# First stage of a four-layer graph network on eight cores: weight splits on three engines, another tile order, and late tiles inside the first head steps

**Profile.** One profiled execution on the slowest core, in us unless ns is written; L12 is line 12 of the kernel. 1 busy time (PEld: TensorE's weight loads), 2 busy tenths in 40 slices (PEclk: granted clock), 3 DMA queues, 4 the chain that ended last, 5 costly groups with the idle time before them and its releaser, 6 DMA issues.

```text
span 457.8 us, 9657 instructions; the slowest of 8 cores (455.3 to 457.8 us)
## 1 busy us (share of the span) xinstructions
PE 433.1 (95%) x3792; PEld 383.7 (84%) x3792; DVE 353.0 (77%) x721; ACT 278.6 (61%) x480; POOL 112.4 (25%) x193
## 2 busy tenths in 40 slices
PE   8788899999999989999999999999999999999995
PEld 7676678878878878698988998889998899988995
DVE  5767899899899996866675878557766778857776
ACT  3327999899899788643537565434454645546552
POOL 2120630220220110230000576304450045400443
PEclk9999999999999999999999999999999999999999
DMA  6699601101108501251124220500000000000001
GB/s 170 172 216 196 146 0 49 47 2 48 47 3 242 141 3 34 93 185 53 40 57 162 93 93 5 134 2 1 0 1 0 2 1 1 0 1 2 24 24 46
DMA packets 18829, 29.08 MB, mean 64 GB/s; under 512 B 3544, under 2 KB 13152, under 8 KB 18784
## 3 DMA queue, kind: packets, MB, share of 16 engines
q1 hardware_dynamic: 18768, 28.46, 22.8%
q10 hardware_dynamic: 16, 0.00, 0.0%
HBM read 21.11 MB, written 1.05 MB: 48 GB/s over the span
## 4 chain that ended last, share of the span: by engine, by line
PE 68%; DVE 14%; ACT 9%; issue 4%; DMA 3%; POOL 2%; SPq 0%; DVEq 0%; ACTq 0%
PE heads_ps_t L1662 7%; PE heads_ps_o L1676 6%; PE att_ps_t L500 5%; PE att_ps_o L404 4%; PE att_ps_o L405 4%; PE att_ps_o L406 4%; PE att_ps_s L404 4%; PE att_ps_s L405 4%; PE att_ps_s L406 4%; PE heads_ps_s L1636 4%; DVE heads_score L1750 3%; ACT heads_prob L1573 3%; DMA q_stack<-mask 1%; DVE dir_y L985 1%; DMA proj_w_raw<-L_gnn_wk 1%
## 5 line engine op out<-in xcount | busy, mean ns | idle before, releaser
L1750 DVE CUSTOM_DVE_ANT_0 heads_score<-heads_ps_s,bias_bias 128x1024 f32<-128x1024 f32 x64 | 77.7, 1216 | 10.4 <-PE heads_ps_s L1636 10.4
L1573 ACT ACTIVATE heads_prob<-heads_score,heads_row_min 128x1024 f32<-128x1024 f32 x64 | 73.5, 1149 | 20.1 <-DVE heads_row_min L1750 18.7
L1662 PEld LDWEIGHTS heads_ps_t<-ident,heads_prob 128*128 128x128 f32 x512 | 57.9, 140 | 23.0 <-ACT heads_prob L1573 10.7
L1662 PE MATMUL heads_ps_t<-ident,heads_prob 128*128 128x128 f32 x512 | 68.3, 275 | 7.5 <-DVE heads_attT_lo L1770 2.5
L346 ACT ACTIVATE att_prob_hi<-att_ps_t 128x512 fp32r<-128x512 f32 x48 | 26.2, 596 | 49.8 <-PE att_ps_t L500 49.8
L1636 PE MATMUL heads_ps_s<-k_stack,q_stack 96*128 96x512 f32 x128 | 45.0, 433 | 3.1 <-DMA q_stack<-mask 1.6
L1081 POOL TENSOR_TENSOR bias_bias<-bias_bias,bias_edges 128x1024 f32<-128x1024 f32 x8 | 19.2, 2397 | 111.2 <-DVE bias_bias L1067 111.2
L1756 DVE COPY heads_probT<-heads_ps_t 128x512 f32<-128x512 f32 x64 | 43.8, 685 | 0.3 <-PE heads_ps_t L1662 0.2
L404 PE MATMUL att_ps_o<-v_hi,att_prob_hi 128*128 128x256 f32 x144 | 41.6, 289 | 0.0
L405 PE MATMUL att_ps_o<-v_lo,att_prob_hi 128*128 128x256 f32 x144 | 40.1, 279 | 0.0
L406 PE MATMUL att_ps_o<-v_hi,att_prob_lo 128*128 128x256 f32 x144 | 40.0, 278 | 0.0
(11 more groups left out here) (335 smaller groups left out, 1153.0 us busy)
## 6 DMA issues: line engine op xcount, KB each, us to landing
bias_bias<-adj SPq DMA_DIRECT2D x8, 512.0 KB, 3.4
mask<-adj SPq DMA_DIRECT2D x4, 1024.0 KB, 5.4
dir_adj_sb<-adj_turned SPq DMA_DIRECT2D x8, 512.0 KB, 3.5
k_stack<-mask SPq DMA_DIRECT2D x12, 256.0 KB, 5.8
q_stack<-mask SPq DMA_DIRECT2D x6, 384.0 KB, 7.2
mask<-L_gnn_w SPq DMA_DIRECT2D x2, 1024.0 KB, 9.5
x_a<-x SPq DMA_DIRECT2D x4, 256.0 KB, 4.6
out<-x_a SPq DMA_DIRECT2D x8, 128.0 KB, 1.7
```

Source lines behind the costliest of these rows:

```text
L1573: act.activation(prob[n % 2][:], score[n % 3][:], ACT.Exp, bias=row_min[n % 3][:], scale=-1.0, accum_out=sums[g % 3][:, h:h + 1]).then_inc ...
L1662: mm = pe.transpose(bank("turn", n, k)[:, c * P:(c + 1) * P], prob[n % 2][:, at:at + P], ident[:])
L1750: dve.tensor_tensor_reduce(score[n % 3][:], ps_s[n % 2][:], bias.bias[g % 2][:], 1.0, 3.0e38, ALU.add, ALU.min, row_min[n % 3][:]).then_in ...
```

**Old kernel.**

| | us |
|---|---|
| median of 3 runs | 460.82 (459.48 to 461.08) |
| profiled execution's own time | 459.57 |
| span of its slowest core | 457.8 (cores 455.3 to 457.8) |
| PE busy | 433.1 (95%) |
| VectorE (DVE) busy | 353.0 (77%) |
| ScalarE (ACT) busy | 278.6 (61%) |
| GpSimd (POOL) busy | 112.4 (25%) |

**Reference program.**

```python
nx = _ln(x, ln1_g, ln1_b)
q = (nx @ wq + bq).reshape(b, s, H, HD).transpose(0, 2, 1, 3)
k = (nx @ wk + bk).reshape(b, s, H, HD).transpose(0, 2, 1, 3)
v = (nx @ wv + bv).reshape(b, s, H, HD).transpose(0, 2, 1, 3)
bias = jnp.where(adj_matrix > 0, 0.1 * edge_attr_matrix * adjf, -jnp.inf)[:, None]
scores = jnp.einsum('bhqd,bhkd->bhqk', q, k) / np.sqrt(HD) + bias
attn = jax.nn.softmax(scores, axis=-1)
out = jnp.einsum('bhqk,bhkd->bhqd', attn, v)
...
```

**Modification.** The tiles of the first stage come in another order, and each has a named bank in place of a ring. ScalarE makes the high parts of the weights; VectorE makes the low parts of K's weights, GpSimd those of Q's and V's. The inverse deviation comes from Ln and Exp on ScalarE in place of GpSimd's power. The second half's statistics stand behind the first K tile's low weights. TensorE's filler transposes are placed anew. The copies for heads 0 to 3 stand in another order, two V tiles and both late Q tiles are done around the first scores and in the first steps, and the output weights are loaded behind the late copies.

```diff
     HT = T // 2
     XQ = 4
-    SEQ = [("X", 0), ("X", 1), ("K", 0, 0), ("X", 2), ("X", 3), ("K", 1, 0), ("K", 0, 1), ("K", 1, 1), ("Q", 0, 0), ("Q", 1, 0),
+    SEQ = [("X", 0), ("X", 1), ("K", 0, 0), ("K", 1, 0), ("X", 3), ("X", 2), ("Q", 0, 0), ("K", 0, 1), ("K", 1, 1), ("Q", 1, 0),
            ("V", 0), ("V", 1), ("V", 2), ("V", 3), ("Q", 0, 1), ("Q", 1, 1)]
+
+    HOMES = [0, 1, 2, 3, 4, 5, 6, 0, 1, 4, 5, 0, 1, 7, 7, 7]
     AT = {tile: n for n, tile in enumerate(SEQ)}
     LATE = [tile for tile in SEQ if tile[0] == "Q" and tile[2] == 1]
-    COPIES = [("K", 0, 0), ("K", 1, 0), ("K", 0, 1), ("Q", 0, 0), ("K", 1, 1), ("Q", 1, 0)]
+    COPIES = [("K", 0, 0), ("Q", 0, 0), ("K", 0, 1), ("K", 1, 0), ("K", 1, 1), ("Q", 1, 0)]
     with ExitStack() as ctx:
 ...
-                pool.tensor_tensor(ln_c[:, 2, half], ln_c[:, 3, half], e[1], ALU.mult).then_inc(rstd_done, 1)
+            def low_weights(k):
+
+                i = 2 * k
+                pool.wait_ge(gain_made, 1)
+                pool.wait_ge(w_in[i], 16)
+                for c in range(DC):
+                    pool.tensor_tensor(w_gain[:, c, :], w_raw[i][:, c, :], gain_of(i, c).to_broadcast([P, D]), ALU.mult).then_inc(w_scaled, 1)
+                for c in range(DC):
+                    pool.wait_ge(w_scaled, DC * k + c + 1)
+                    pool.wait_ge(w_high, DC * weights_at[i] + c + 1)
+                    pool.tensor_tensor(by_head(w_lo[i], i, c), in_heads(w_gain, c), by_head(w_hi[i], i, c).bitcast(F32), ALU.subtract)\
+                        .then_inc(w_split_p, 1)
+
+            low_weights(0)
+            second = slice(HT, T)
+            pool.wait_ge(stats_done, T)
+            pool.tensor_tensor(ln_c[:, 3, second], mean_var[:, second, 0], small[:, 1:2].to_broadcast([P, HT]), ALU.mult).then_inc(minus_made, 1)
+            pool.wait_ge(minus_made, 1)
+            pool.wait_ge(rstd_made, 2)
+            pool.tensor_tensor(ln_c[:, 2, second], ln_c[:, 3, second], ln_c[:, 1, second], ALU.mult).then_inc(shift_made_p, 1)
+            low_weights(1)
+            for c in range(DC):
+                pool.tensor_copy(shift_wide[:, c, :], col[:, 1, c:c + 1].to_broadcast([P, P])).then_inc(wide_made, 1)
             bias.make_bias(pool, 0)
 ...
-        def high_late(act):
-            for tile in LATE:
-                high_part(act, tile)
-
-        def low_late(dve):
-            for tile in LATE:
-                low_part(dve, tile)
-
-        def project_late(pe):
-            for tile in LATE:
-                pe.wait_ge(low, AT[tile] - RING + 1)
-                project(pe, tile)
+        def wait_home(pe, n):
+
+            before = [m for m in range(n) if HOMES[m] == HOMES[n]]
+            if before:
+                pe.wait_ge(low, before[-1] + 1)
+
+        def high_late(act, i):
+            high_part(act, LATE[i])
+
+        def low_late(dve, i):
+            low_part(dve, LATE[i])
+
+        def project_late(pe, i):
+            wait_home(pe, AT[LATE[i]])
+            project(pe, LATE[i])
+
+        def weigh_free(pe):
+            pe.wait_ge(low, AT[LATE[-1]] + 1)
+
+        def project_values(pe, i):
+            n = AT["V", i]
+            wait_home(pe, n)
+            for r in range(2):
+                ts = slice((2 * i + r) * P, (2 * i + r + 1) * P)
+                for c in range(DC):
+                    mm = three(pe, home[n][:, r * D:(r + 1) * D], zT_hi[:, c, ts], zT_lo[:, c, ts], w_hi[2][:, c, :],
+                               w_lo[2][:, c, :], c, DC - 1)
+            mm.then_inc(full, 1)
+
+        def store_values(dve, i):
+            n = AT["V", i]
+            dve.wait_ge(full, n + 1)
+            dve.tensor_tensor(v[:, 2 * i:2 * i + 2, :, :], home[n][:].rearrange("p (t h d) -> p t h d", t=2, h=H),
+                              v_bias[:].rearrange("p (h d) -> p h d", h=H).unsqueeze(1).to_broadcast([P, 2, H, HD]),
+                              ALU.add).then_inc(low, 1)
 ...
+            def inverse_deviation(j):
+
+                half = slice(j * HT, (j + 1) * HT)
+                act.wait_ge(stats_done, (j + 1) * HT)
+                act.activation(ln_c[:, 0, half], mean_var[:, half, 1], ACT.Ln, bias=small[:, 2:3]).then_inc(log_made, 1)
+                act.wait_ge(log_made, j + 1)
+                act.activation(ln_c[:, 1, half], ln_c[:, 0, half], ACT.Exp, scale=-0.5).then_inc(rstd_made, 1)
+
 ...
+            def high_weights(i):
+
+                act.wait_ge(col_made, 1)
+                if i == 0:
+                    act.wait_ge(gain_made, 1)
+                act.wait_ge(w_in[i], 16)
+                for c in range(DC):
+                    act.activation(by_head(w_hi[i], i, c), in_heads(w_raw[i], c), ACT.Identity, scale=gain_of(i, c)).then_inc(w_high, 1)
+
+            act.wait_ge(ready, 4)
+            inverse_deviation(0)
             normalise(0)
+            high_weights(1)
             for n, tile in enumerate(SEQ):
 ...
+                    high_weights(0)
+                    high_weights(2)
+                    inverse_deviation(1)
+                if tile == ("K", 1, 0):
                     normalise(1)
+                if tile == ("Q", 0, 0):
+                    for part in range(2):
+                        bias.make_edges(act, 0, part)
                 if tile[0] == "V" or tile in LATE:
                     continue
                 if tile[0] == "X":
                     act.wait_ge(full, n + 1)
                     ts = slice(2 * tile[1] * P, (2 * tile[1] + 2) * P)
-                    act.activation(zT_hi[:, :, ts], ring[n % RING][:].rearrange("p (c n) -> p c n", c=DC), ACT.Identity).then_inc(high, 1)
+                    act.activation(zT_hi[:, :, ts], home[n][:].rearrange("p (c n) -> p c n", c=DC), ACT.Identity).then_inc(high, 1)
                 else:
                     high_part(act, tile)
-                if tile == ("Q", 1, 0):
-                    for part in range(2):
-                        bias.make_edges(act, 0, part)
 ...
-                if tile in LATE:
+                if tile[0] == "V" or tile in LATE:
                     continue
                 kind = tile[0]
-                ps = ring[n % RING]
-                if n >= RING:
-
-                    pe.wait_ge(low, n - RING + 1)
+                if tile == ("K", 0, 0):
+                    shift_columns(1)
+                    keep_busy(4)
+                    order_columns(1)
+                    keep_busy(8)
+                    pe.wait_ge(w_split_d, DC)
+                if tile == ("X", 2):
+
+                    pe.wait_ge(qk_bias_made, 1)
+                    shift_columns(0)
+                if tile == ("Q", 0, 0):
+                    pe.wait_ge(w_split_p, DC)
+                wait_home(pe, n)
                 if kind == "X":
                     pe.wait_ge((z_done_a, z_done_d)[tile[1] % 2], HT // 2 * (tile[1] // 2 + 1))
                     for c in range(DC):
                         for r in range(2):
-                            mm = pe.transpose(ps[:, (2 * c + r) * P:(2 * c + r + 1) * P],
+                            mm = pe.transpose(home[n][:, (2 * c + r) * P:(2 * c + r + 1) * P],
                                               z[:, 2 * tile[1] + r, c * P:(c + 1) * P], ident[:])
-                elif kind == "V":
-                    if tile[1] == 0:
 ...
-                if tile == ("K", 0, 0):
-                    order_columns(1)
-                if tile == ("X", 3):
-
-                    pe.wait_ge(qk_bias_made, 1)
-                    shift_columns(0)
-                if tile == ("K", 0, 1):
+                if tile == ("Q", 0, 0):
                     order_columns(0)
+            pe.wait_ge(w_split_p, 2 * DC)
+            pe.wait_ge(wide_made, DC)
+            pe.wait_ge(qk_bias_made, 2)
+            for c in range(DC):
+                mm = pe.matmul(ps_c[:, D:2 * D], shift_wide[:, c, :], w_raw[2][:, c, :], start=(c == 0), stop=(c == DC - 1))
+            mm.then_inc(shift_v, 1)
+            for i in range(2):
+                project_values(pe, i)
 ...
             def normalise(j):
-                dve.wait_ge(rstd_done, j + 1)
+                dve.wait_ge(rstd_made, j + 1)
+                if j == 0:
+                    dve.scalar_tensor_tensor(ln_c[:, 2, 0:HT], mean_var[:, 0:HT, 0], -1.0, ln_c[:, 1, 0:HT], ALU.mult, ALU.mult)\
+                       .then_inc(shift_made_d, 1)
                 for t in range(j * HT + HT // 2, (j + 1) * HT):
-                    dve.tensor_scalar(z[:, t, :], x_tok[:, t, :], ln_c[:, 1, t:t + 1], ln_c[:, 2, t:t + 1], ALU.mult, ALU.add)\
+                    dve.tensor_scalar(z[:, t, :], x_tok[:, t, :], mean_var[:, t, 0:1], ln_c[:, 1, t:t + 1], ALU.subtract, ALU.mult)\
                        .then_inc(z_done_d, 1)
-            def high_weights(i):
-
-                dve.wait_ge(w_in[i], 16)
+            def low_weights(i):
                 for c in range(DC):
```

(139 more changed lines are left out.)

74 lines of the change are left out of this document (20 added, 54 removed).

**After the run.** The edit saved 0.68% of the run time.

The changed kernel takes 457.2 us (median of 4 runs, 457.05 to 457.44) against 460.15 us beside it: a ratio of 0.9932, with a 95% interval of 0.9915 to 0.9949. That is 2.95 us less, where 6.8 were forecast. The profiled execution took 457.44 us.

What follows compares the result with a forecast made beforehand. The chain of tiles, copies for heads 0 to 3 and head steps was taken as the bound. A loop start 10 us earlier, less 1.75 and 1.5 given back, gains 6.8: 460.8 to 454.0 us, range 450.5 to 458.0.

Steps and rivals of the forecast that it cites:

- The chain: Weights, statistics and transposes lead to projected tiles, DMA copies into the stacks of heads 0 to 3, then the head steps.
- The first K tile, 2.5 us earlier: First stage: 1.32 us of second-half statistics leave its path and ScalarE takes the weights' rounding; about 2.5 us earlier.
- The last needed tile at 21 us, the copies landed at 27: Heads 0 to 3: Q(0,0) ahead of K(0,1), K(1,0)'s copy (3.6 us) behind theirs; last tile about 21 us, copies about 27.
- the 7 us: Copies that heads 0 to 3 need: landing at about 27 us, 7 us earlier than the 34.24 of before.
- The start of the loop, 10 us earlier: Late tiles no longer ahead of the loop: its first transposes near 30 us, about 10 earlier than 40.
- What is given back, 1.75 + 1.5 = 3.25 us: First eight steps: 1.5 to 2 us waiting for heads 4 to 7's copies, 1.5 us for late tiles in full steps.
- The wait for the copies of heads 4 to 7: Third step: 1.9 MB, 8.8 us at 220 GB/s, landing near 35 us; a wait of 1.5 to 2 us.
- the late tiles in the full steps: 2 times 0.70 us on ScalarE and as much on VectorE, in steps already nearly full: 1.5 us.
- The other side, slow weight splits on GpSimd: Splits hold Q(0,0), copies land no earlier than 34 us, late tiles cost 2 to 3 us more: 463 us; slower 0.03.

**Why the prediction had the direction and the size of what is given back right, and the start of the loop wrong.**

In what follows a core is at full pace when its first K matmuls of 512 columns start 0.23 us apart. On three of the eight cores of the changed kernel's profiled execution some of them started 0.43 us apart: half pace.

**Main cause.** The kernel became 2.95 us faster because the loop of head steps starts 5.5 us earlier in the mean of the cores, of which 2.75 us are lost again in its first twelve steps (the mean span is 2.6 us shorter). The earlier start has two parts. The first scores start 3.8 us earlier: the last tile that the first four heads need is ready earlier (21.64 us in place of 25.57 on a core at full pace, where the first scores moved from 32.0 to 27.8), the copies of K(1,0), which these heads don't need, no longer stand in front of that tile's, and TensorE has two V tiles less to do ahead of the first scores. The other 1.7 us are the late Q tiles, which left the stretch from the first scores to the first transposes while those two V tiles came into it.

Four parts were put back in the changed kernel, one at a time. With the tile order of before it took 460.16 us, a ratio of 0.9994 to the kernel before against 0.9932 for the whole change; up to some 1.5 us of that is a side effect of the edit, a bias that came late. With the copies in their old order it took 462.63 us (1.0056), as TensorE then stood idle for 3.7 to 5.2 us ahead of the first scores and ran the V tile behind them at half the clock. With the late Q tiles ahead of the loop it took 458.97 us (0.9975), and with all V tiles ahead of the first scores 458.73 (0.9974). These losses add up to far more than the gain, so the parts lean on one another: the copy order alone in the kernel before brought no measurable gain (459.41 us, ratio 0.9987, interval up to 1.001), as TensorE was at the V tiles until 31.7 us there and waited only 0.7 us in the mean for the last copy. The split of the weights over three engines and the inverse deviation on ScalarE were not put back, so their share is not shown by a run. With them in place and only the tile order put back, the first scores came 1.2 us earlier than in the kernel before.

**The chain was named rightly.** The prediction took the path of weights, tiles, copies, first scores and loop as the one that sets the end. The three kernels whose first transposes came more than 2 us later than in the changed kernel (late tiles ahead of the loop again, copies or tiles in the order of before again) were all slower than it. The chain doesn't hold everything: with all V tiles ahead of the first scores the kernel was slower too, though its first transposes came no later in the mean of the cores. Why was not separated.

**The first K tile, 2.5 us earlier: mis-sized.** It came 1.0 us earlier on a core at full pace (12.87 to 11.88) and 0.4 in the mean of the cores. The second half's statistics did leave its path. But the other half of the forecast, that ScalarE takes the rounding of the weights, turned against it: VectorE waited 0.90 us for ScalarE's high parts, then took 1.55 us for the low parts in place of 1.12, and ended them at 10.47 us in place of 9.76. The low parts of the X tiles, which K needs next, ended at 11.73 us in place of 12.72. On three cores the filler transposes ahead of K also ran at half pace.

**The last needed tile at 21 us, the copies landed at 27: near on a core at full pace, wrong on the slowest.** The first gives 21.64 us for the tile and 27.8 for the first scores. The slowest core of the profiled execution gives 25.36 and 31.6 us, as it ran its transposes and its first K tiles at half pace. The 6 us from the tile to the landing were right on both (6.2 and 6.3 to the first scores). In the mean of the cores the first scores came 3.8 us earlier, not 7, and on the core at full pace 4.2: the 7 us set the landing of the slowest core before (34.24) against an instant that only a core at full pace reaches. No step of the prediction had a core that is later than the others. The kernel before has this spread too: over the runs its slowest core is 1.8 us behind the mean core, and 1.8 in the changed kernel. So the half pace hides the gain in one profile without explaining why it was small.

**The start of the loop, 10 us earlier: the step that failed.** It was 5.5 us in the mean of the cores, 39.18 to 33.67. Of the 4.5 us that are missing, 3.2 are missing already at the first scores. The rest lies behind them: the prediction allowed 3 us from the landing to the first transposes, and it takes 4.3 (27.81 to 32.12). The first scores, minimum and exponential alone take 3.45 of these; that is what was left when the two V tiles were taken out. The V tiles, for which the prediction had no term, add the other 0.9.

**What is given back, 1.75 + 1.5 = 3.25 us: near in size, paid a little later than forecast, and split otherwise.** Of the 5.5 us, 2.1 were lost by the eighth step and 0.65 in the next four, 2.75 together. The run with the late tiles put back ahead of the loop shows where, on one core at full pace: its first eight steps took 13.6 us, as before, against 16.0, and the next four 8.43 against 9.12, together 3.1 us. The wait for the copies of heads 4 to 7 stood at the third step as forecast, but it was 0.35 to 0.96 us, 0.7 in the mean of the cores, and not 1.5 to 2; the late tiles in the full steps make up the other 2 us, where 1.5 were forecast. Moving the late tiles still pays: putting them back gave 458.97 us, and 1.3 us more on the mean core.

**The other side, slow weight splits on GpSimd, did not come.** The splits end before they are needed: on the core at full pace GpSimd ended Q's at 13.9 us, and Q(0,0) followed the X tiles at 16.6 without a wait.

The sum was then 5.5 - 2.1 - 0.65 - 0.15 = 2.6 us in the mean span, against 10 - 3.25 = 6.8. The 457.2 us lie in the range of 450.5 to 458.0, close to its upper end, and the forecast gain was over twice the measured one: the range held by its width and not by the working.

**What to carry to other kernels.**

Earlier data is worth only what the engine that uses it can turn into an earlier start: before pricing an earlier copy, read what that engine is busy with until then, and the chain of small steps behind it. Work moved from ahead of a loop into its first steps is not hidden when those steps are full; here 2.75 of 4.6 us came back in the mean of the cores. Where eight cores must all end, read one instant on every core before explaining a small difference by the slowest one.

**What the runs showed of the hardware that was not expected.**

In the same program some cores run part of the first stage at half pace, and the slower cores are not the same ones from run to run. In the profiled execution of the changed kernel these were cores 3, 5 and 7. Core 3, timeline of TensorE with the lines between left out, and its window:

```profile
14.28 0.78 PE L1251 MATMUL proj_ring<-proj_zT_hi,proj_w_hi 128*128 128x512 f32 x1
...
15.71 0.63 PE L1251 MATMUL proj_ring<-proj_zT_hi,proj_w_hi 128*128 128x512 f32 x1
...
16.99 0.63 PE L1251 MATMUL proj_ring<-proj_zT_hi,proj_w_hi 128*128 128x512 f32 x1
```

```profile
12.00:16.00 4.00, 4.00 (x17) 3.71 (x16) 3.36 (x13) 1.54 (x5) 2.63 (x6) 1.00 0.65 257
```

Three matmuls of 512 columns take 1.28 to 1.43 us here, 0.43 each and more, against 0.23 each on core 0. The granted clock is yet written as 1.00, so at the start of a span the pace of the matmuls has to be read beside that column. The Trainium skill, "TensorE: Matmul & The Clock Gate", section "Wait — 56ns, not 53.3ns?", gives 426.7 ns between starts at 512 columns for the slow clock, and the 0.43 us of this trace agree. On core 5 the column does show the fall to 0.50 (1.2 GHz). TensorE there had 1.52 us without work ahead of the first X tile; but core 1 had 2.45 us at the same place and kept the full pace, so the idle time alone does not tell which core falls. Core 5:

```profile
10.00:12.00 2.00, 1.98 (x18) 1.76 (x16) 2.00 (x7) 2.00 (x5) 0.87 (x2) 0.85 0.90 253
12.00:14.00 2.00, 2.00 (x10) 2.00 (x11) 2.00 (x7) 1.03 (x3) 2.00 (x3) 0.50 0.65 240
14.00:16.00 2.00, 2.00 (x8) 1.58 (x8) 1.12 (x7) 0.67 (x3) 1.16 (x4) 0.79 0.18 72
```

On one core the pace rose behind nothing but transposes. Core 0 had run nothing else when its fillers changed from 4.10 us for 18 (0.23 each) to 1.14 for 8 (0.14 each):

```profile
1.63 4.10 PE L1376 MATMUL proj_ring<-ident 128*128 128x128 f32 x18 [1.63 <-POOL ident L1198]
5.67 0.58 PE L1382 MATMUL proj_ps_c<-ident,proj_vec_rows 2*128 2x2 f32 x4
6.18 1.14 PE L1376 MATMUL proj_ring<-ident 128*128 128x128 f32 x8
```

The Trainium skill, "TensorE: Matmul & The Clock Gate", section "Part 4: PE-mode transpose", says that the full clock doesn't engage in transpose mode; this trace, with 0.14 us for a transpose in place of 0.23, shows otherwise, and the measurement decides. Why core 3 stayed slow under the same fillers (1.97 us for 8) is open.
